# Two chained feed-forward products and a gated linear attention on eight cores: operand stores in two parts, weight preparation in smaller pieces over both product stages

### What does this kernel compute?

```python
xn = _layernorm(x, axis=-1)
# attention: q, k, v, gate logits and output gate are products of xn
S = S * jnp.exp(g_t)[:, None] + k_t[:, None] * v_t[None, :]   # scan over tokens
o = q_t @ S
o = o * rsqrt(mean(o * o) + EPS) * g_norm_weight * silu(xn @ Wg)
attn = o @ Wo
# feed-forward, width 4096
h = relu(xn @ w1 + b1)
ffn = h @ w2 + b2
x = x + attn + ffn
```

### What does the change do?

- The store of `Hq` is in two parts with semaphores of their own; the pieces lie in the buffer in the order of `H_AT`, so that pieces 1 and 4 go first. The load of an operand in stage B is unchanged in size.
- Weight preparation goes in 64 pieces of 1024 columns instead of 32 of 2048. 26 are prepared in steps 4 to 29 of stage A, with one buffer set of their own; 38 in stage B, in units with n % 8 in 0, 1, 2, 4, 5, 7, with two buffer sets, loaded two ahead.
- Statistics (`stats`, `inverse`, `norm`) have four small buffers instead of two and run two steps ahead; the first split of w1 is put behind the second and third step instead of ahead of them.
- The last low parts of stage A come behind the first additions of stage B, the first split of w2 ahead of them; some loads change places, and `triu` and `ones128` are set in stage B.
- Buffers of the stage change have new places, and the waits for all stores of y ahead of the attention stage become waits of each buffer's first user for the pair of stores that it needs.

```diff
+    H_AT = {1: 0, 4: 1, 2: 2, 5: 3, 7: 4, 6: 5, 3: 6}
     jobs = [(mn, h, q) for h in range(4) for mn in ("wq", "wk", "wv", "wg", "wo")
-            for q in range(1 if mn in ("wq", "wk") else 2)]
+            for q in range(2 if mn in ("wq", "wk") else 4)]
+    PQ = 4
+    NA = NQ - 2 - PQ
-    slots = [n for n in range(8, NB) if n % 8 in (0, 1, 2, 3, 5)]
+    slots = [n for n in range(8, NB) if n % 8 in (0, 1, 2, 4, 5, 7)]
...
 # tensor_prog, stage B
+            if n < 2 and i in (1, 2, 5):
+                if (n, i) == (1, 1):
+                    te.wait_ge(s_r21, NQ)
+                elif (n, i) == (0, 5):
+                    te.wait_ge(s_d12, NQ)
+                elif (n, i) == (1, 5):
+                    te.wait_ge(s_d11, NQ)
+                elif (n, i) == (0, 1):
+                    te.wait_ge(s_r21, NQ - 1)
...
-        te.wait_ge(s_r21, NQ)
-        te.wait_ge(s_d12, NQ)
-        te.wait_ge(s_d11, NQ)
...
 # vector_prog, h_early
             if q > 1:
-                v.wait_ge(s_hst[q % 2], 16 * (q // 2))
+                v.wait_ge(s_hst1[q % 2], 16 * (q // 2))
...
 # vector_prog, start and stage A
         stats(0)
+        neg_mean(0)
         stats(1)
+        neg_mean(1)
+        stats(2)
+        neg_mean(2)
         x_operands(0)
-        w1_lo(0, W_ORDER)
         for cp in range(1, JC):
-            stats(cp + 1)
+            stats(cp + 2)
             x_operands(cp)
+            if cp < 3:
+                w1_lo(0, W_ORDER[2 * (cp - 1):2 * cp + 3 * (cp - 1)])
...
             if w + 1 < NW:
                 w1_lo(w + 1, W_ORDER[5 * p:5 * p + 2 + 3 * (1 - p)])
+            else:
+                w2_lo(p, W_ORDER)
             h_late(q)
-            if q >= NQ - 2:
-                w2_lo(q - NQ + 2, W_ORDER)
+            if q + 1 < NQ:
+                h_lows(q)
...
 # scalar_prog, stage A
             h_late(q)
             hi_sums(q)
-            if q >= NQ - 2:
-                w2_hi(q - NQ + 2)
+            if PQ <= q < PQ + NA:
+                prep_hi(q - PQ)
...
 # vector_prog, scalar_prog and gpsimd: ahead of the attention stage
-        for t in range(1, NT):
-            v.wait_ge(s_ys[t], 16 * JC)
...
 # gpsimd
+        def prep_load(k):
+            mn, h, q = jobs[k]
+            src = prep_src[mn][h, :, q * 1024:(q + 1) * 1024]
+            if k < NA:
+                if k > 0:
+                    gp.wait_ge(s_pll, k)
+                gp.dma_start(out=pa_f[:], in_=src).then_inc(s_plf, 16)
+            else:
+                b = (k - NA) % 2
+                if k > NA + 1:
+                    gp.wait_ge(s_pll, k - 1)
+                gp.dma_start(out=pl_f[:, b * 1024:b * 1024 + 1024], in_=src).then_inc(s_plfb[b], 16)
...
+            if n in job_at:
+                k = job_at[n]
+                prep(k)
+                if k + 2 < len(jobs):
+                    prep_load(k + 2)
...
 # sync_prog
-        def store_h(q):
+        def store_h(q, part):
             w, p = quads[q]
-            sy.wait_ge(s_l11, q + 1)
-            sy.wait_ge(s_l21, q + 1)
-            sy.wait_ge(s_hlo, 5 * (q + 1))
-            sl = slice((w % 2) * 14 * C, (w % 2 + 1) * 14 * C)
-            sy.dma_start(out=h_d[p, :, w // 2, :, sl].rearrange("j p n -> p j n"),
-                         in_=Hq[q % 2][:].rearrange("p j a c -> p j (a c)")).then_inc(s_hst[q % 2], 16)
+            if part == 0:
+                sy.wait_ge(s_l11, q + 1)
+                sy.wait_ge(s_hlo, 5 * q + 1)
+                a, b, done = 0, 4, s_hst1[q % 2]
+            else:
+                sy.wait_ge(s_l21, q + 1)
+                sy.wait_ge(s_hlo, 5 * (q + 1))
+                a, b, done = 4, 14, s_hst2[q % 2]
+            at = (w % 2) * 14 * C
+            sy.dma_start(out=h_d[p, :, w // 2, :, at + a * C:at + b * C].rearrange("j p n -> p j n"),
+                         in_=Hq[q % 2][:, :, a:b, :].rearrange("p j a c -> p j (a c)")).then_inc(done, 16)
```

More of the change, by code:

```diff
@@ L131, in build_program @@
     lnf = [lnf1, [b11[1], b12[1], b22[1], b21]]
[L132 to L138, removed]
+    bst = [put(204.5 + i / 16, f"a_bst{i}", [128, 12]) for i in range(4)]
+    mv = [put(204.75 + i / 32, f"a_mv{i}", [128, 2]) for i in range(4)]
+    inv = [put(204.875 + i / 32, f"a_inv{i}", [128, 1]) for i in range(4)]
+    nmi = [put(205 + i / 32, f"a_nmi{i}", [128, 1]) for i in range(4)]
+    pa_f = put(140, "a_plf", [128, 1024])
+    pa_h = put(144, "a_plh", [128, 1024], BF16)
+    pa_l = put(146, "a_pll", [128, 1024], BF16)
+    W2C = [put(kb, f"b_w2c{i}", [128, 7, 2, 512], BF16) for i, kb in enumerate((112, 8, 126, 158.5))]
     Hr = [put(28 + 7 * i, f"b_h{i}", [128, 2, 14, C], BF16) for i in range(4)]
-    acc_kb = {0: 112, 4: 116, 1: 120, 2: 56, 3: 60}
-    for i in range(5, NJ):
-        acc_kb[i] = 64 + 4 * (i - 5)
+    acc_kb = {0: 0, 1: 4, 2: 56, 3: 60, 4: 140, 5: 76, 6: 80, 7: 84, 8: 88, 12: 92, 9: 96, 13: 100,
+              10: 104, 14: 64, 11: 68, 15: 72}
     acc = [put(acc_kb[j], f"f_acc{j}", [128, D]) for j in range(NJ)]
-    b2bc = put(140, "b_b2bc", [128, D])
+    b2bc = put(144, "b_b2bc", [128, D])
     triu = put(144, "c_triu", [128, 128])
@@ L160, in build_program @@
         wsb[mn] = put(kb, f"w_{mn}", [128, 2, 8, C], BF16)
-    xah = put(0, "a_xah", [128, JC, 8, C], BF16)
+    xah = put(112, "a_xah", [128, JC, 8, C], BF16)
     xal = put(8, "a_xal", [128, JC, 8, C], BF16)
@@ L210, in build_program @@
     jobs = [(mn, h, q) for h in range(4) for mn in ("wq", "wk", "wv", "wg", "wo")
-            for q in range(1 if mn in ("wq", "wk") else 2)]
-    job_no = {jb: i for i, jb in enumerate(jobs)}
-    slots = [n for n in range(8, NB) if n % 8 in (0, 1, 2, 3, 5)]
-    job_at = {slots[k]: k for k in range(len(jobs))}
+            for q in range(2 if mn in ("wq", "wk") else 4)]
+    PQ = 4
+    NA = NQ - 2 - PQ
+    wo_no = {k: i + 1 for i, k in enumerate(k for k, jb in enumerate(jobs) if jb[0] == "wo")}
+    slots = [n for n in range(8, NB) if n % 8 in (0, 1, 2, 4, 5, 7)]
+    job_at = {slots[k - NA]: k for k in range(NA, len(jobs))}
+    nth_of = lambda k: (k - NA) // 2 + 1
+    PREP_B = [sum(1 for k in range(NA, len(jobs)) if (k - NA) % 2 == i) for i in range(2)]
     prep_src = {"wq": wq_l, "wk": wk_l, "wv": wv_l, "wg": wg_l, "wo": wo_l}
@@ L265, in build_program @@
     s_hlst = sem("b12_out")
-    s_ys = [sem(f"y_out{t}") for t in range(NT)]
+    Y_PAIR = {4: 0, 5: 0, 6: 1, 7: 1, 8: 2, 12: 2, 9: 3, 13: 3, 10: 4, 14: 4, 11: 5, 15: 5}
+    s_ys = [sem(f"y_moved{i}") for i in range(6)]
     s_acc = [sem(f"acc_in{j}") for j in range(NJ)]
-    s_hst = [sem(f"h_out{p}") for p in range(2)]
+    s_hst1 = [sem(f"h_out_a{p}") for p in range(2)]
+    s_hst2 = [sem(f"h_out_b{p}") for p in range(2)]
+    s_plfb = [sem(f"prep_in_b{i}") for i in range(2)]
+    s_plob = [sem(f"prep_out_b{i}") for i in range(2)]
     s_hld = [sem(f"h_in{i}") for i in range(4)]
@@ L541, in stats @@
             for n in (2 * cp, 2 * cp + 1):
-                i = n % 2
+                i = n % 4
                 v.wait_ge(s_x[n % 6], 16 * (n // 6 + 1))
+                if n > 3:
+                    v.wait_ge(s_nmi, n - 3)
+                    v.wait_ge(s_inv, n - 3)
                 for hf in range(2):
@@ L568, in x_operands @@
             lo(1, f21, flat(X[:, 1, 1, jj]), flat(X[:, 1, 0, jj]))
+            if 0 < cp and cp + 2 < 2 * JC:
+                neg_mean(cp + 2)
             if cp > 0:
@@ L714, in vector_prog @@
                     add(n - back, i)
+            if n == 0:
+                h_lows(NQ - 1)
             if n < NB:
@@ L739, in v_copy @@
                 v.wait_ge(s_kv, 2 * ((ui - 2) * JC + j + 1))
+            elif ui == 0:
+                v.wait_ge(s_ys[Y_PAIR[5 + j // 2]], 32)
+            elif j in (1, 2):
+                v.wait_ge(s_ys[Y_PAIR[4]], 32)
             v.tensor_copy(vs[ui % 2][j][:], fbank(n)[:]).then_inc(s_fdve, 1)
@@ L789, in wo_add @@
                                    in1=ac[j][:, dsl], op0=ALU.mult, op1=ALU.add).then_inc(s_wacc, 1)
-        for t in range(1, NT):
-            v.wait_ge(s_ys[t], 16 * JC)
         v.wait_ge(s_triu, 3)
-        v.wait_ge(s_plo, 32 * len(jobs))
+        for i in range(2):
+            v.wait_ge(s_plob[i], 32 * PREP_B[i])
         for i in range(12):
@@ L856, in inverse, with norm @@
                 act(inv[i][:], inv[i][:], AF.Exp, scale=-0.5).then_inc(s_inv, 1)
[L858 to L862, removed]
+        def norm(cp):
+            for n in (2 * cp, 2 * cp + 1):
+                i = n % 4
+                sc.wait_ge(s_nmi, n + 1)
+                act(xring[n % 6][:], xring[n % 6][:], AF.Identity, bias=nmi[i][:],
+                    scale=inv[i][:]).then_inc(s_norm, 1)
         def x_blocks(cp):
@@ L953, in w2_hi, with prep_hi @@
                 act(W2C[w % 4][:, i - 1, 0], src[i], AF.Copy).then_inc(s_vh, 1)
+        def prep_hi(k):
+            mn, h, q = jobs[k]
+            if k < NA:
+                f, hi = pa_f[:], pa_h[:]
+                sc.wait_ge(s_plf, 16 * (k + 1))
```

(183 more changed lines are left out.)

72 lines of the change are left out of this document (40 added, 32 removed).

### What did one profiled run look like?

The page is one execution under the profiler, slowest core; times in us unless marked ns, Lnnn a source line. Parts: engine busy times, 40 slices in busy tenths (PEclk is TensorE's granted clock), DMA queues, the critical chain, the costliest instruction groups (busy, mean ns, idle before and its releaser), DMA issues.

```text
span 3339.4 us, 41315 instructions; the slowest of 8 cores (3321.2 to 3339.4 us)
## 1 busy us (share of the span) xinstructions
PE 2990.1 (90%) x13056; PEld 1376.5 (41%) x13056; DVE 1602.4 (48%) x2260; ACT 920.5 (28%) x2000; POOL 595.7 (18%) x525
## 2 busy tenths in 40 slices
PE   1399998987697898888899999999999999999997
PEld 1144433333243343333444444444444444444443
DVE  5565556666665656553333334343433344334433
ACT  4344334344112212220222222222222222222222
POOL 3532222222544444441000000000000000000000
PEclk6698899999798998899999999999999999999999
DMA  3333323334767677667303341333214321343111
GB/s 104 92 129 114 114 101 114 114 114 137 222 206 226 225 228 210 223 214 241 104 15 101 108 114 54 105 101 101 90 62 127 101 89 39 113 139 95 38 46 51
DMA packets 133600, 410.85 MB, mean 123 GB/s; under 512 B 11168, under 2 KB 43936, under 8 KB 125200
## 3 DMA queue, kind: packets, MB, share of 16 engines
q1 hardware_dynamic: 110736, 310.43, 29.8%
q0 software_dynamic: 22656, 97.80, 8.7%
HBM read 292.64 MB, written 115.34 MB: 122 GB/s over the span
## 4 chain that ended last, share of the span: by engine, by line
PE 56%; DMA 16%; DVE 9%; issue 7%; ACT 6%; POOL 5%; DVEq 0%; ACTq 0%; SPq 0%; POOLq 0%
PE pb L450 6%; PE pb L449 6%; PE pb L448 6%; DMA h_d<-a_h 4%; PE pb L477 3%; PE pb L479 3%; PE pb L478 3%; POOL b_pll L1317 3%; PE pb L435 3%; PE pb L351 3%; PE pb L436 3%; PE pb L437 3%; DMA b_plf<-wg_l 3%; PE pb L354 3%; PE pb L356 3%
## 5 line engine op out<-in xcount | busy, mean ns | idle before, releaser
L379 PE MATMUL pb<-b_w2c,b_h 128*128 128x512 bf16 x896 | 350.2, 391 | 109.1 <-DVE f_acc L708 92.2
L351 PE MATMUL pb<-a_xc,a_w1c 128*128 128x512 bf16 x896 | 364.0, 406 | 86.0 <-ACT a_b L844 55.3
L746 DVE RECIPROCAL k_e<-k_e 128x512 f32<-128x512 f32 x64 | 214.6, 3353 | 416.4 <-ACT k_e L844 416.4
L708 DVE TENSOR_TENSOR f_acc<-pb,f_acc 128x512 f32<-128x512 f32 x448 | 301.5, 687 | 206.1 <-PE pb L382 205.3
L354 PE MATMUL pb<-a_xc,a_w1c 128*128 128x512 bf16 x896 | 363.2, 405 | 0.0
L356 PE MATMUL pb<-a_xc,a_w1c 128*128 128x512 bf16 x896 | 362.3, 404 | 0.0
L381 PE MATMUL pb<-b_w2c,b_h 128*128 128x512 bf16 x896 | 350.0, 391 | 0.0
L382 PE MATMUL pb<-b_w2c,b_h 128*128 128x512 bf16 x896 | 349.0, 390 | 0.0
L1362 POOL DMA_DIRECT2D out<-f_acc x16 | 8.5, 531 | 1688.3 <-DVE f_acc L788 1688.3
L821 DVE SCALAR_TENSOR_TENSOR st_S<-st_S,k_alast,pb 128x512 f32<-128x512 f32 x128 | 94.2, 746 | 231.6 <-PE pb L525 226.4
L1317 POOL TENSOR_TENSOR b_pll<-b_plf,b_plh 128x1024 bf16<-128x1024 f32 x64 | 140.4, 2207 | 316.4 <-ACT b_plh L844 316.0
(11 more groups left out here) (198 smaller groups left out, 4798.0 us busy)
## 6 DMA issues: line engine op xcount, KB each, us to landing
h_d<-a_h SPq DMA_DIRECT2D x32, 1792.0 KB, 6.6
b_h<-h_d SPq DMA_DIRECT2D x64, 896.0 KB, 6.8
a_w1f<-w_l SPq DMA_DIRECT2D x16, 1024.0 KB, 5.7
b_w2f<-w_l SPq DMA_DIRECT2D x16, 1024.0 KB, 10.3
w_wvh<-wv_hi SPq DMA_DIRECT2D x32, 512.0 KB, 8.6
w_wvl<-wv_lo SPq DMA_DIRECT2D x32, 512.0 KB, 9.9
w_wgh<-wg_hi SPq DMA_DIRECT2D x32, 512.0 KB, 10.2
w_wgl<-wg_lo SPq DMA_DIRECT2D x32, 512.0 KB, 12.7
```

The source lines that it names most:

```text
L351: te.matmul(bank[:], W[:, i - 1, 0, k, :], X[:, i - 1, 0, :, k, :], start=(i in (1, 2, 5) and k == 0), stop=False, skip_group_check=True)
L379: te.matmul(bank[:], hh, W[:, i - 1, 0, :], start=(i in (1, 2, 5) and z == 0), stop=False, skip_group_check=True)
L708: v.tensor_tensor(out=acc[j][:, dsl], in0=b_bank(n, i)[:], in1=acc[j][:, dsl], op=ALU.add).then_inc(s_add, 1)
```

### What were the times without the change?

| | before |
|---|---|
| median of 3 runs | 3344.35 us (3337.12 to 3729.22) |
| the profiled execution: its time, its span | 3340.98 us, 3339.4 us |
| granted TensorE clock, die 0 and die 1 | 0.954, 0.946 |
| busy in the span: TensorE, VectorE, ScalarE, GpSimd | 2990.1, 1602.4, 920.5, 595.7 us |
| TensorE busy from 0 to 96 us (the first product starts at 96.4) | 14.82 us, clock 0.66 |
| TensorE busy from 96 to 230 us | 89.48 us, clock 0.81 |
| TensorE busy from 840 to 960 us (stage B starts at 853.5) | 86.76 us, clock 0.86 |
| TensorE busy from 1600 to 1740 us | 130.32 us, clock 0.96 |
| TensorE busy from 1740 to 3340 us | 1555.27 us, clock 1.00 |

### Faster or slower?

New time over old: 0.957, so faster.

| | before | after |
|---|---|---|
| median of 4 executions | 3342.49 us (one of them at 3729.22) | 3198.57 us (3186.94 to 3206.42) |
| ratio of after to before | | 0.957, 95% interval 0.953 to 0.962 |
| span of the profiled execution (core 5) | 3339.4 us | 3202.4 us |
| granted TensorE clock by core | 0.944 to 0.963 | 0.969 to 0.979 |
| VectorE, ScalarE, GpSimd busy | 1602.4, 920.5, 595.7 us | 1578.6, 924.1, 639.7 us |

The account below looks back on a forecast made before the run. TensorE was taken to set the length of each of three successive stages; the terms 75 + 30 + 35 + 10 + 15 + 20 + 10 - 10 = 185 us off gave 3159 us, range 3085 to 3245.

Parts of the forecast that it names:

- stage B: Second product stage, to about 1600 us: 75 of 92 us of TensorE's stops go, and about 30 more from the clock.
- stage A: First product stage, to about 840 us: storing the first two pieces early takes off about 35 us of stops, clock 10.
- the preparation moved into it: First product stage: preparation work put between ScalarE's and GpSimd's steps costs some 10 us.
- the clock: First product stage: only 10 us counted for TensorE's granted clock, since fewer stops do not always buy a full one.
- The double buffer: Second product stage: the 38 preparations left there are double-buffered, part of what takes 75 us of stops off.
- The passage between the stages: From 840 to 960 us, where TensorE is busy for 86.8: should give 20 us.
- The start: First 96 us, TensorE busy for 14.8: statistics two steps ahead and the later weight split should save 15 us.
- The passage to attention: Passage into attention, no longer held by every store of y: should give 10 us.
- The other side: Both product stages: 0.82 clock without stops returns over 200 us, ScalarE's new work the rest, about 3350 us; no separate chance.

### Why was the prediction right, and where it was not?

The kernel took 3198.6 us, 144 less than before; 3159 us with a range of 3085 to 3245 was predicted. Direction and range held. That the total came within 40 us is in part luck: stage A gave 37 us more than was predicted and stage B 59 less.

Two causes made the gain, and they overlap. The first is the store of the stage A operands in two parts: ScalarE had stood 170.4 us for the store of the buffer two steps back, and what it makes is what TensorE waits for. With the two-part store alone the kernel took 3247.2 us (0.971 of the time before), and stage A 649.7 us instead of 743.1. The second is the rest of the change, which works in stage B, where the attention weights are prepared in smaller and fewer pieces (26 of 64 are done in stage A): with all of it but the two-part store the kernel took 3221.6 us (0.964), and stage B 628.7 us instead of 703.5. Together they give 0.957, not the 0.935 or so that the two would give if their gains added up. 23 us of what is lost is the cost of the pieces in stage A; that stage B is some 29 us longer with the two-part store than without is measured and not explained.

Point by point, on core 5:

- Stage A was to bring 35 us of stops and 10 of clock, less 10 for the preparation moved into it, and brought 72. The term that was mis-sized most is the clock: TensorE's busy time for the same matmuls fell from 649 to 606 us, so 43 us where 10 were counted. Cores 0 to 3 had no stretch at 0.82 before; there the clock gave 21 to 26 us and the stops 44 to 54, for nearly the same sum. The stops fell by 29 us in the whole change. Without the preparation pieces they would have fallen by 52: that run took 647.8 instead of 670.9 us for the stage, at the same busy time, so the pieces cost 23 us and not 10, and w1 loads landed in 6.1 instead of 12.4 us. The other changes in that stage add little beside the two-part store, since without the preparation it took 647.8 us with them and 649.7 without (the two-part store alone).
- In stage B ScalarE, first in line for preparation loads, was to be the cause of the 92.2 us of waits for VectorE's additions, and 75 of these were to go, with 30 of clock. They fell by 75.5, to 16.7 us. The part of it that failed is that this leads to a stage 105 us shorter: it became 46 us shorter (45 to 70 over the eight cores). First, a wait that was not counted came up: TensorE reached operands before they had landed, and 46.4 us of waits for operand loads, 3.2 before, took the place of more than half of those 75.5. Second, the clock gave 7 us and not 30, as TensorE's busy time went from 608 to 601 us. 27 us of the new waits lie later than 120 us after stage A. They fell to 4.4 us with one of each pair of w2 loads issued three units later, and the stage then took 622 instead of 657 us; they fell to 1.6 us with the pairs as they were and the preparation pieces loaded one ahead instead of two. So neither the pairs nor the preparation loads make them alone.
- The double buffer, which allows loads two pieces ahead, was named among the reasons for which the change frees stage B. Loading one piece ahead left the kernel's time as it was (3191 to 3214 us): from 960 to 1380 us ScalarE again waited 84.7 us for the loads of one matrix, where it had waited 89.4 before, and yet TensorE's waits for additions were 27.5 us in all and not 92.2. The slots alone, with full pieces, brought no shorter kernel (3356 us) and some 12 us in stage B. What remains is the number and the size of the pieces together with the slots; the two were not taken apart.
- The passage between the stages was to give 20 us and gave 4. In the 120 us from the last product of stage A TensorE stood for 33.4 us before (13.6 for the split of w2, 18.2 for additions, 1.6 for operand loads) and for 36.2 us after (19.5 for operand loads, 16.7 for additions): one wait replaced another. In every run that had the two-part store and the rest of the change these waits for operand loads stayed at 15 to 22 us on every core; with the two-part store alone they were under 2. Which part of the rest brings them was not tried.
- The start was to give 15 us and gave 6.8 until the first product. TensorE's stops ahead of it changed places, with 18.1 us as the longest where 26.7 was; VectorE's split of w1 is still 9.8 of the first 100 us of the chain of work that ends last. The passage to attention was to give 10 and all that follows stage B gave 8.0. Neither was tried by itself.
- The other side, a clock of 0.82 through stretches without stops, did not come in the changed kernel: its cores were granted 0.99 to 1.00 from 230 to 700 us. With one piece ahead cores 4 to 7 ran from 230 to 400 us without a stop at 0.94 to 0.95, and their stage A took 672 to 674 us, no longer than the 675 to 677 us of cores 0 to 3, which were granted 1.00 and stopped more.

Together: 37 us more than predicted in stage A, and 59 less in B, 16 less in the passage, 8 less at the start and 2 less behind, leave 48 of the 185 us out of the profiled span. The step that failed is the size of stage B, by a wait that the prediction did not count and by a clock that gave back less than it took for granted.

### What carries over to other kernels?

When a buffer's reuse waits for a store, look at which engine stands in that wait and who waits for that engine: splitting the store, so that the part that is rewritten first also leaves first, was worth 93 us of a stage with no work removed, and 47 us of it beside the other changes. Two changes that are each worth 3 to 4% need not add up; take each away from the whole as well as trying it alone. When stops are taken off the engine that sets the end, count what its faster pace will reach next, here operand loads that stood behind larger ones in the same queue while other loads ran beside them. Work moved into a stage where the engines have room still shares its DMA engines, and its program order.

### What did the runs show of the hardware?

Two kinds of DMA traffic that each cost little cost much together. The rates and shares are of core 5 from 400 to 700 us, the landing times medians over all w1 loads. The two-part store alone moved 131 GB/s at a DMA share of 0.38, and w1 loads landed in 7.8 us; preparation with the one-part store moved 173 GB/s at 0.52, and they landed in 5.7 us, as before the change; both together moved 179 GB/s at a share of 0.75, and they landed in 12.4 us. It is not the same on every core: in that last execution cores 2 and 3 moved 181 to 183 GB/s at a share of 0.59 to 0.61, and their stage A took 658 and 664 us where core 5 took 671. The cause of this was not tried.

From 230 to 400 us core 5 of the kernel before did not stop, and was granted a clock of 0.82. Its matmuls in that stretch (start, length):

```profile
300.99 0.44 PE L351 MATMUL pb<-a_xc,a_w1c 128*128 128x512 bf16 x1
301.25 0.44 PE L354 MATMUL pb<-a_xc,a_w1c 128*128 128x512 bf16 x1
301.52 0.43 PE L356 MATMUL pb<-a_xc,a_w1c 128*128 128x512 bf16 x1
```

They start 0.26 us apart, evenly, between the 0.43 us at the 1.2 GHz level and the 0.21 to 0.22 us at 2.4 GHz. Cores 4 and 5 had it in that execution, while cores 6 and 7 of the same die were granted 0.96; those had it later, 0.81 from 736 to 818 us. The Trainium skill, "TensorE: Matmul & The Clock Gate", section "Seeing it yourself", tells of such a level, 13/16 of the clock, for a whole die once three of its cores run dense matmuls. The level agrees (0.81); that it takes the whole die does not, by the 0.96 of two cores beside it, nor does it come whenever the load is dense, since all eight cores of the changed kernel were granted 1.00 over the same stretch, and all eight with the two-part store alone 1.00 without a stop. Nor did it cost those two cores much: stage A took some 743 us on cores 4 and 5 and 736 to 740 on the other six, since TensorE stopped less where its clock was lower.
